# The gelu of gathered dot products as one ScalarE instruction of its tanh form

## What was changed

The pair's dot products go to ScalarE as they are, and one activation returns their gelu. The factor 0.5 is part of that function, so `weigh` no longer halves the weights. A load of the function's table is written ahead of the wait for the dot products of every pair. The calls of `gelu_pair` stand where those of `tanh_pair` stood.

```diff
--- before.py
+++ after.py
@@ -235,11 +235,7 @@
         inv_total = sb("inv_total", [P, PH])
 
         dot = sb("dot", [P, 2, 2 * TOPK])
-        dot2 = sb("dot2", [P, 2 * TOPK])
-        cubic = sb("cubic", [P, 2 * TOPK])
-        tanh_in = sb("tanh_in", [P, 2, 2 * TOPK])
-        tanh = sb("tanh", [P, 2, 2 * TOPK])
-        gated = sb("gated", [P, 2 * TOPK])
+        gelu = sb("gelu", [P, 2, 2 * TOPK])
         val = sb("val", [P, 2, 2 * TOPK])
         acc = sb("acc", [P, ON_DVE, DIM])
         summed_d = sb("summed_d", [P, DIM])
@@ -316,7 +312,7 @@
         landed = [sem(f"landed{i}") for i in range(RING)]
 
         applied, row_summed = sem("applied"), sem("row_summed")
-        tanh_ready, tanh_done, val_ready = map(sem, ("tanh_ready", "tanh_done", "val_ready"))
+        dotted, pair_gelued, val_ready = map(sem, ("dotted", "pair_gelued", "val_ready"))
         scaled = sem("scaled")
         sum_read = sem("sum_read")
         out_ready, out_free = sem("out_ready"), [sem("out_free0"), sem("out_free1")]
@@ -915,10 +911,10 @@
                 act_e.wait_ge(mix_made, at(38, m * 2 + 2))
                 activate(q_pos[:, :], bank_c[1][:, :], ACT.Copy).then_inc(num_copied, 1)
 
-            def tanh_pair(q, pair):
-                act_e.wait_ge(tanh_ready, at(39, q * (GSLOTS // 2) + (pair + 1)))
-                activate(tanh[:, pair % 2, :], tanh_in[:, pair % 2, :], ACT.Tanh,
-                         scale=0.7978845608028654).then_inc(tanh_done, 1)
+            def gelu_pair(q, pair):
+                nc.scalar.preload_act_table(ACT.Gelu_apprx_tanh)
+                act_e.wait_ge(dotted, at(39, q * (GSLOTS // 2) + (pair + 1)))
+                activate(gelu[:, pair % 2, :], dot[:, pair % 2, :], ACT.Gelu_apprx_tanh).then_inc(pair_gelued, 1)
 
             def scale_rows(q, slot):
 
@@ -988,7 +984,7 @@
                     scale_rows(q, 2 * c - 1)
                 if st == ATTN_AT:
                     qk_exps(m)
-                tanh_pair(q, c)
+                gelu_pair(q, c)
                 soft = c % CHUNKS == 0
                 if k is not None and not soft:
                     nc.scalar.preload_act_table(ACT.Sqrt)
@@ -1249,10 +1245,8 @@
             def weigh(g):
 
                 w = weight[:, g % 2, :].rearrange("p (h k) -> p h k", h=PH)
-                s = step(v.tensor_tensor(w, expd[:, :, :], inv_total[:, :].unsqueeze(2).broadcast_to([P, PH, TOPK]),
-                                         ALU.mult))
-                after(s)
-                step(v.tensor_scalar(weight[:, g % 2, :], weight[:, g % 2, :], 0.5, None, ALU.mult))
+                step(v.tensor_tensor(w, expd[:, :, :], inv_total[:, :].unsqueeze(2).broadcast_to([P, PH, TOPK]),
+                                     ALU.mult))
 
             def dense_rows(q, d):
 
@@ -1359,26 +1353,21 @@
                 d = dot[:, pair % 2, :]
                 for k in range(TOPK):
                     col = slot % 2 * TOPK + k
-                    s = step(v.tensor_tensor_reduce(ring[:, r, k, 0:DIM], ring[:, r, k, 0:DIM], tok[:, g % 2, 0:DIM],
-                                                    1.0, 0.0, ALU.mult, ALU.add, d[:, col:col + 1]))
-                if slot % 2:
-                    after(s)
-                    s = step(v.tensor_tensor(dot2[:, :], d, d, ALU.mult))
-                    after(s)
-                    s = step(v.tensor_scalar(cubic[:, :], dot2[:, :], 0.044715, 1.0, ALU.mult, ALU.add))
-                    after(s)
-                    v.tensor_tensor(tanh_in[:, pair % 2, :], cubic[:, :], d, ALU.mult).then_inc(tanh_ready, 1)
+                    last = v.tensor_tensor_reduce(ring[:, r, k, 0:DIM], ring[:, r, k, 0:DIM], tok[:, g % 2, 0:DIM],
+                                                  1.0, 0.0, ALU.mult, ALU.add, d[:, col:col + 1])
+                    if slot % 2 and k == TOPK - 1:
+                        last.then_inc(dotted, 1)
+                    else:
+                        step(last)
 
             def apply(q, slot):
 
                 g, head, r, pair = slot // PH, slot % PH, slot % RING, slot // 2
                 if slot % 2 == 0:
-                    dve.wait_ge(tanh_done, at(65, q * (GSLOTS // 2) + (pair + 1)))
-                    s = step(v.scalar_tensor_tensor(out=gated[:, :], in0=tanh[:, pair % 2, :], scalar=1.0,
-                                                    in1=dot[:, pair % 2, :], op0=ALU.add, op1=ALU.mult))
+                    dve.wait_ge(pair_gelued, at(65, q * (GSLOTS // 2) + (pair + 1)))
                     dve.wait_ge(scaled, at(27, q * GSLOTS + (slot + 1)))
-                    after(s)
-                    v.tensor_tensor(val[:, pair % 2, :], gated[:, :],
+                    after(steps[0])
+                    v.tensor_tensor(val[:, pair % 2, :], gelu[:, pair % 2, :],
                                     weight[:, g % 2, head * TOPK:(head + 2) * TOPK], ALU.mult).then_inc(val_ready, 1)
                 dve.wait_ge(val_ready, at(40, q * (GSLOTS // 2) + (pair + 1)))
                 after(steps[0])
```

## The computation

```python
w_down = w_down_embed[indices]
w_up = w_up_embed[indices]
x = jnp.einsum('nd,nhkd->nhk', q_tok, w_down)
x = jax.nn.gelu(x)                       # the tanh form
vals = x * jax.nn.softmax(best_s, axis=-1)
out = jnp.einsum('nhk,nhkd->nd', vals, w_up)
```

## Where the time went without the edit

| | |
|---|---|
| time, median of 3 runs | 9878.04 us (9876.87 to 9879.82) |
| the profiled execution: its own time | 9866.41 us |
| its span | 9864.7 us |
| TensorE matmul busy | 7934.2 us (80%) |
| VectorE busy | 7566.4 us (77%) |
| GpSimd busy | 7137.6 us (72%) |
| ScalarE busy | 4991.6 us (51%) |
| TensorE's mean granted clock | 0.866 |

### One profiled run, no edit

One profiled execution on the slowest core, in us unless ns is written; L12 is line 12 of the kernel. 1 busy time (PEld: TensorE's weight loads), 2 busy tenths in 40 slices (PEclk: granted clock), 3 DMA queues, 4 the chain that ended last, 5 costly groups with the idle time before them and its releaser, 6 DMA issues.

```text
span 9864.7 us, 145574 instructions
## 1 busy us (share of the span) xinstructions
PE 7934.2 (80%) x31102; PEld 5703.4 (58%) x31102; DVE 7566.4 (77%) x40087; ACT 4991.6 (51%) x9601; POOL 7137.6 (72%) x7318
## 2 busy tenths in 40 slices
PE   8788868888788788887888878888779888778752
PEld 6556546656566565664666655666556665456530
DVE  3678877888777887788877888778877788777775
ACT  3445445555455455554555545555445555445431
POOL 0777777677776777777776767777777677777777
PEclk7889879889888898888998988998889898888875
DMA  1334445545554445544555444554455544554543
GB/s 31 106 106 130 134 137 152 138 131 148 151 149 136 133 143 156 144 134 135 146 156 139 137 138 143 155 144 137 138 147 154 135 140 140 144 137 132 139 136 100
DMA packets 982822, 1338.76 MB, mean 136 GB/s; under 512 B 598929, under 2 KB 730386, under 8 KB 967186
## 3 DMA queue, kind: packets, MB, share of 16 engines
q0 software_dynamic: 350208, 956.77, 34.6%
q1 hardware_dynamic: 631698, 372.24, 13.5%
HBM read 1202.62 MB, written 125.83 MB: 135 GB/s over the span
## 4 chain that ended last, share of the span: by engine, by line
PE 30%; POOL 25%; DVE 17%; issue 11%; ACT 4%; DMA 1%; DVEq 0%; POOLq 0%; ACTq 0%; SPq 0%
POOL ring L471 25%; PE bank_a L543 4%; DVE ring L1362 4%; PE bank_c L543 3%; PE bank_u L664 3%; PE bank_c L575 2%; PE bank_s L630 2%; PE bank_d L703 2%; PE bank_d L685 2%; PE bank_a L584 2%; PE bank_d L693 2%; PE bank_b L584 2%; PE bank_a L575 1%; PE bank_b L555 1%; DVE acc L1390 1%
## 5 line engine op out<-in xcount | busy, mean ns | idle before, releaser
L471 POOL DMA_INDIRECT ring<-in_experts,expert x7296 | 7135.1, 978 | 2710.6 <-issue 2395.8
L1362 DVE CUSTOM_DVE_ANT_0 ring<-ring,tok 128x128 f32<-128x128 f32 x7296 | 1615.7, 287 | 365.0 <-DMA ring<-in_experts,expert 344.7
L664 PE MATMUL bank_u<-ring,ident 128*128 128x512 f32 x1824 | 1103.9, 697 | 201.7 <-ACT ring L930 141.7
L930 ACT ACTIVATE ring<-ring,val 128x128 f32<-128x128 f32 x3648 | 1147.6, 390 | 88.6 <-DVE val L1381 88.6
L920 ACT ACTIVATE tanh<-tanh_in 128x16 f32<-128x16 f32 x456 | 98.3, 216 | 2115.2 <-DVE tanh_in L1370 2115.2
L1390 DVE SCALAR_TENSOR_TENSOR acc<-ring,val,acc 128x128 f32<-128x128 f32 x3192 | 904.0, 346 | 18.5 <-DVE val L1381 5.5
L543 PE MATMUL bank_a<-h,dw 128*128 128x256 f32 x3584 | 887.4, 401 | 0.0
L685 PE MATMUL bank_d<-dense_q,down 128*128 128x256 f32 x1792 | 592.6, 462 | 334.0 <-DVE dense_acc L1319 248.4
L703 PE MATMUL bank_d<-hot_a,hot_b 128*128 128x256 f32 x1792 | 600.9, 468 | 313.8 <-DVE hot_b L1295 244.6
L543 PE MATMUL bank_c<-h,dw 128*128 128x256 f32 x3584 | 816.0, 379 | 0.0
L543 PEld LDWEIGHTS bank_a<-h,dw 128*128 128x128 f32 x3584 | 691.6, 199 | 158.5 <-issue 65.7
(11 more groups left out here) (205 smaller groups left out, 14891.5 us busy)
## 6 DMA issues: line engine op xcount, KB each, us to landing
ring<-in_experts,expert POOLq DMA_INDIRECT x7296
masks_d<-staged SPq DMA_DIRECT2D x112, 1024.0 KB, 4.7
mask<-masks_d SPq DMA_DIRECT2D x224, 512.0 KB
down<-in_down_t SPq DMA_DIRECT2D x448, 128.0 KB
up<-in_up_b SPq DMA_DIRECT2D x448, 128.0 KB
out<-outt SPq DMA_DIRECT2D x114, 64.0 KB
xin<-in_x SPq DMA_DIRECT2D x32, 200.0 KB
w<-in_w SPq DMA_DIRECT2D x2, 1536.0 KB
```

Of the source, the lines that this page charges most:

```text
L471: pool.indirect_dma_start(ring[:, slot % RING, k, :], None, t["experts"], bass.IndirectOffsetOnAxis(ap=expert[:, g % 2, col:col + 1], axis=0),
L664: mm(bank_u[:, :].rearrange("p (k d) -> p k d", d=DIM), ident[:, :], ring[:, slot % RING, ON_DVE:TOPK, DIM:2 * DIM], start=(head == 0), st ...
L930: last = activate(up_row, up_row, ACT.Copy, scale=val[:, pair % 2, col:col + 1])
L1362: s = step(v.tensor_tensor_reduce(ring[:, r, k, 0:DIM], ring[:, r, k, 0:DIM], tok[:, g % 2, 0:DIM], 1.0, 0.0, ALU.mult, ALU.add, d[:, col: ...
```

## On the chip

New time over old: 0.988, so faster.

The changed kernel takes 9759.2 us (median of 4 runs, 9753.52 to 9761.07) against 9877.46 us (4 runs on the same chip, 9873.29 to 9879.82). The ratio is 0.988, with a 95% interval of 0.9863 to 0.9897: 118 us, or 1.2%, faster. The span of the profiled execution fell by 113.0 us, from 9864.7 to 9751.7.

A forecast was written before the change was run, and what follows sets the result against it. GpSimd's gathers were taken to set the pace, with at most 313 us within reach; some 16 late pairs in seven quads, 31 to 90 us, were taken as 45 us, loads hidden: 9833 us, 9775 to 9876 us 8 times in 10.

The forecast's parts named there:

- late pairs: Pairs in which the consumers, not GpSimd's gathers, are late; only there would shorter VectorE work count, 45 us taken in all.
- Only the 0.28 us of the gated product count; the 0.52 us vanish in VectorE's wait for std: In late pairs VectorE waits 1.43 us for std anyway, so of 0.8 us saved mostly only 0.28 us shorten the chain.
- Some 16 late pairs in each of seven quads: Count of pairs where the saving pays: 31 us at 0.28 us each, 90 us at the full 0.8 us.
- In most of the kernel GpSimd sets the pace: GpSimd's 7296 gathers of 978 ns bound most of the kernel; shorter VectorE work is worth nothing there.
- nothing below 9565 us: Floor for shorter consumer work: 285 us of GpSimd's wait for TensorE and some 28 us behind DVE, 313 us.
- The 456 table loads are hidden: ScalarE's 1283 ns load before each gelu, 585 us, should hide in its 4.6 us idle a pair before the dots.
- The way to the other side: In late pairs ScalarE's idle is too short, gelu and exponentials up to 1.28 us later: 9990 us; slower by over 0.2%, 0.09.

## Looking back

### Why the forecast had the direction and missed the size

The forecast was 9833 us, 45 us faster: late pairs, times what counts in each, with the table loads hidden. The kernel became 118 us faster, 9877 to 9759 us.

**Main cause.** The three small VectorE operations between the dot products and the tanh were most of it. Taken out of the old kernel alone, with the tanh left on ScalarE, they won 109 us (9870.97 to 9761.67 us). The forecast had given their 0.52 us a pair nearly nothing. The gain is uneven. A quad is four sequences, worked in 56 cycles of one pair each, and nearly all of it was won in cycles 10 to 41, where the consumers fall behind the gathers (the late stretch, cycles counted from 0): 709.0 to 685.7 us a quad with the whole change. Fourteen of these 32 cycles became shorter by more than the 0.8 us that VectorE was rid of in each, 1.5 us on average, and make up 21.3 of the 23.4 us.

**"Only the 0.28 us of the gated product count; the 0.52 us vanish in VectorE's wait for std."** This step failed, the forecast's price of a late pair. It was read from one cycle, where VectorE waited 1.43 us for std (the standard deviation of a layer norm), and for that cycle it was right. TensorE was at work in 19.83 of its 19.86 us, and it was TensorE's convolution that held up the squares from which std comes: with the change the second square only waited longer, 1.73 instead of 1.14 us, and std came 10.39 us after the first dot product in both kernels. The cycle takes 19.80 us now, so there not even the 0.28 us counted. But it lies outside the late stretch, as cycle 3 of its quad, and what holds in it does not hold where time is lost. In a late cycle, number 21, the squares waited only for the tanh and the load of the sqrt's table (1.28 us) behind it on ScalarE. They started 6.27 us after the first dot product before and start 5.66 us after it now, so std moved forward with the tanh.

An earlier tanh alone is less than half of it. With the three operations kept on VectorE, but put behind the release of the tanh, the kernel won 47 us; the other 62 of the 109 us came only when VectorE did not do them at all. In the same late cycle TensorE then idled 1.52 us instead of 2.15 us for the squares, but next 0.83 us for a sum of VectorE's that stands behind the three operations (0.19 us with the whole change), and the cycle was only 0.4 us shorter. There two chains end nearly together, and both had to be shorter. In cycles 35 to 41 VectorE was busy 90% of the time; the earlier tanh won 0.7 us there, and leaving the operations out 7.0 us a quad.

**"Some 16 late pairs in each of seven quads."** The forecast gave no row for this count. As a count of late cycles it was half of the 32. As a count of cycles that pay it was close to the fourteen above. So the larger miss is the price: even 16 pairs at the full 0.8 us would be 90 us, and 118 us were won. GpSimd's stalls are a poor guide to either: in the trace before it stalled for TensorE for over 0.5 us in 12 cycles of a quad, and a ring of seven slots shows a stall only after the consumers have lost its whole depth.

**"In most of the kernel GpSimd sets the pace."** Its own work and issue are 9531 of the 9865 us, and the bound drawn from them, nothing below 9565 us, was right but far from the result. It does not follow that a consumer's time is worth nothing meanwhile. Before the change VectorE waited for gathers only 103 times, 344.7 us in all, for 912 slots; else they had already landed, and time that it lost there could stall GpSimd later.

**"The 456 table loads are hidden."** Right within 12 us: with the loads alone added to the old kernel it took 12.3 us more (9883.29 us, ratio 1.0013, 1.0003 to 1.0023). ScalarE idled 4.6 us a pair ahead of the tanh, and the load, 1283 ns, is written ahead of that wait. The exponentials went from 88 to 114 loads, as the forecast had it, and the 12 us cover these too. In the trace the loss stands in cycles 24 and 25, 2.0 us a quad. The way to the other side, 110 us slower through late gelus, did not happen.

The Trainium skill, "ScalarE: Activation LUTs", section "What ACT_TABLE_LOAD costs", gives about 1283 ns for the load and a drain of about 1380 ns more for each switch of set. The trace agrees on the first (1283 ns) and not on the second: the gelu ended at 4211.59, the load ran from 4211.61, and the next activation started at 4212.90, so the measurement decides, and no drain is added. By the Trainium skill, "ScalarE: Activation LUTs", section "Table sets: the hidden batching unit", exp and tanh share a set. The trace agrees: with the tanh, 40 of the 128 exponentials needed no load of their own, and with the gelu's table in its place 14.

**The sum.** Without the gated product alone the kernel won 55 us, without the three operations 109 us, together 164 us; less the loads' 12 us that would be 152 us, and the change won 118 us. The two parts overlap: in cycles 10 to 41 they won 6.6 and 21.7 us a quad apart, 28.3 together, and 23.4 in one kernel. And past cycle 41 the consumers meet the gathers: VectorE's waits for them rose from 344.7 to 559.5 us, and cycles 42 to 55 became 3.6 us longer a quad, where the two parts apart add up to 1.4 us. Why they overlap within the late stretch isn't shown.

**What stays open.** Some late cycles got shorter by more than VectorE was rid of: the one above went from 23.73 to 21.11 us, 2.6 us for 0.8. Its granted clock was 0.92 instead of 0.72, and two score matmuls took 1.02 us instead of 1.92. TensorE idled 1.53 us ahead of the matmuls of the squares instead of 2.15 us, but that alone did not bring the higher clock, as with the operations put behind the tanh it idled 1.52 us and the clock was 0.73. The Trainium skill, "TensorE: Matmul & The Clock Gate", Part 1, tells of these two levels, 1.2 and 2.4 GHz, and that idle time brings the lower one. The trace agrees in that the clock fell in this cycle after such an idle time, in both kernels. That the clock lay on the path of this cycle is seen in the kernel without the gated product: the same cycle with the same instructions took 22.00 us in one quad, at a clock of 0.84, and 23.45 us in the next, at 0.73, with 1.39 us of the difference in the time of the matmuls. Over cycles 10 to 41 the same matmuls took 11.5 us less busy time a quad, so if all of that were on the path it would be half of the 23.4 us. How much of it was isn't shown: eight matmuls without a use, put on TensorE ahead of its wait for the squares to keep it at work, cost 191 us in the old kernel, left the clocks of the two versions as far apart as before (0.887 and 0.904), and left a difference of 130.6 us between their times. The halving of the weights, done once in four pairs, was not tried by itself.

### What to carry to other kernels

Before a saved operation is written off against a wait, follow what ends that wait back through the order of each engine: if it stands behind the saved operation on another engine, the wait moves too, and if it is a third engine at work all the time, nothing moves. Do this in a cycle of the stretch where time is lost, since the same wait had one cause in the cycle that the forecast read and another there. Find that stretch by the lengths of the cycles, not by the producer's stalls, since a ring shows a stall only once it is full. And where two chains end nearly together, shortening one of them shows little of what shortening both will bring.

### What the runs showed of the hardware

A table load of ScalarE written ahead of a wait cost nearly nothing: 456 of them, 585 us of work, and 26 more loads ahead of the exponentials added 12.3 us to the time. And the time of a stretch can change through TensorE's granted clock with no change in its work: one cycle of the same program, with the same idle time of 2.15 us in it, took 22.00 us at a clock of 0.84 in one quad and 23.45 us at 0.73 in the next. A shorter idle time, 1.52 us, did not by itself bring the higher clock: with it the same cycle of another version ran at 0.73.
